# A ring of 20 slots instead of 10 for gathered node rows and edge indices in a graph layer

### What does this kernel compute?

```python
x, y = h[src], h[dst]
c = w_comp[etype]                                   # 86 relations, 16 bases
xb = jnp.einsum('ei,bio->ebo', x, weight)
msg = jnp.einsum('eb,ebo->eo', c, xb)
x_hat = x @ A1_w.T + A1_b
y_hat = y @ A2_w.T + A2_b + rel_emb[etype]
a = jnp.tanh(relu(jnp.sum(x_hat * y_hat, axis=-1) / scale))
nei = segment_sum(a[:, None] * msg, dst)
curr = h[src[last_e]] @ self_loop_weight            # last edge of each node
h_new = where(in_deg > 0, nei + curr, 0)
out = layernorm(h + relu(h_new))
```

### What does the change do?

`SLOTS` goes from 10 to 20. With it the first 20 groups are gathered from `src`, 20 reloads of `f_meta` are issued ahead of the first row loads, and the written-out turns and the loop body hold 20 groups: the loop has 11 turns instead of 24, the end 21 groups instead of 11. The row and `q` loads keep their ring of 5 and their distance to the group in work, so their index is rewritten. `w_ps`, the edge weights, lies in PSUM in both kernels.

```diff
-    SLOTS = 10
+    SLOTS = 20
     RS = 5
...
-    assert SLOTS == 2 * RS and NHALF == 2 * NG - 1 and N == NPART * NT == GC * NT and E == GC * GN and N % ZB == 0 and NT % QB == 0 and NT % HB == 0
+    assert SLOTS % RS == 0 and SLOTS % 2 == 0 and NHALF == 2 * NG - 1 and N == NPART * NT == GC * NT and E == GC * GN and N % ZB == 0 and NT % QB == 0 and NT % HB == 0
...
                         sp.wait_ge(u_ready, i * (SLOTS * 2) + (k + 1 - SLOTS) * 2).then_inc(sp_turn, 1)
                         load_meta(g, k % SLOTS)
-                        load_rows(g - RS, k % RS)
-                        load_q(g - RS, k % RS)
+                        load_rows(g - SLOTS + RS, k % RS)
+                        load_q(g - SLOTS + RS, k % RS)
 
                 with sp.Fori(1, TURNS) as i:
                     turn(i, SLOTS)
                 turn(TURNS, ENDG)
-                for g in range(NG - RS, NG):
+                for g in range(NG - SLOTS + RS, NG):
                     sp.wait_ge(u_ready, (g - RS + 1) * 2)
                     load_rows(g, g % RS)
                     load_q(g, g % RS)
```

### What does the profiler show before the change?

How to read it: one execution, slowest core, us unless ns; L and a number is a source line. 1 busy time by engine, 2 the same in 40 slices (tenths; PEclk the granted TensorE clock), 3 DMA queues, 4 the chain that set the end, 5 groups by cost and what they waited for, 6 DMA issues and landing times.

```text
span 2101.4 us, 62586 instructions
## 1 busy us (share of the span) xinstructions
PE 1748.5 (83%) x21319; PEld 1095.6 (52%) x21319; DVE 1531.4 (73%) x2963; ACT 566.8 (27%) x1867; POOL 1498.7 (71%) x1583
## 2 busy tenths in 40 slices
PE   2019899989998999999899989999988888888886
PEld 2005555555555555555555555555555555555555
DVE  3127777777777777777777777777777777777774
ACT  1212222222222222222222222222222222222221
POOL 7407777777777777777777777777777777777761
PEclk9559999999999999999999999999999999999996
DMA  2223333333333333333333333343333333333320
GB/s 76 87 64 65 65 64 61 64 65 62 61 65 63 62 62 65 63 61 64 64 63 61 65 64 62 62 65 63 61 61 61 61 61 61 61 61 61 62 41 31
DMA packets 229577, 130.95 MB, mean 62 GB/s; under 512 B 146904, under 2 KB 227766, under 8 KB 229193
## 3 DMA queue, kind: packets, MB, share of 16 engines
q1 hardware_dynamic: 177956, 102.12, 20.2%
q0 software_dynamic: 50016, 25.71, 13.2%
q10 hardware_dynamic: 1566, 2.62, 0.3%
HBM read 123.75 MB, written 6.53 MB: 62 GB/s over the span
## 4 chain that ended last, share of the span: by engine, by line
POOL 53%; issue 19%; PE 16%; DVE 4%; DMA 2%; another core or an unknown queue 2%; SPq 2%; DVEq 0%; POOLq 0%; ACT 0%
POOL f_x L421 53%; PE ps L660 6%; DVE f_u L866 3%; PE ps L678 3%; DMA acc<-in_edge_type 2%; PE ps L638 2%; PE ps L670 2%; PE ps L640 1%; PE ps L730 1%; PE ps L679 1%; SPq L333 1%; PE ps L648 1%; SPq L322 0%; SPq L351 0%
## 5 line engine op out<-in xcount | busy, mean ns | idle before, releaser
L421 POOL DMA_INDIRECT f_x<-in_x,f_meta x1503 | 1426.7, 949 | 535.3 <-issue 454.4
L660 PE MATMUL ps<-f_u,f_s 128*64 128x272 f32 x6252 | 891.6, 405 | 196.4 <-DVE f_u L866 196.4
L866 DVE TENSOR_TENSOR f_u<-ps,f_x 128x1088 f32<-128x1088 f32 (+1 forms) x783 | 984.9, 1286 | 16.0
L660 PEld LDWEIGHTS ps<-f_u,f_s 128*64 128x64 f32 x6252 | 382.1, 136 | 513.6 <-DVE f_u L866 293.7
L638 PE MATMUL ps<-rel,f_rT 86*128 86x49 bf16 x4698 | 275.5, 186 | 104.4 <-DVE f_rT L834 104.4
L529 ACT COPY f_zs<-ps 128x272 f32<-128x272 f32 x522 | 175.9, 389 | 605.2 <-PE ps L660 604.4
L880 DVE TENSOR_TENSOR acc<-acc,ps 32x64 f32 x521 | 112.0, 215 | 298.2 <-PE ps L679 288.0
L638 PEld LDWEIGHTS ps<-rel,f_rT 86*128 86x128 bf16 x4698 | 244.6, 104 | 116.7 <-DVE f_rT L834 104.5
L521 ACT CAST f_s<-ps 128x192 f32<-128x192 bf16 x522 | 141.1, 322 | 576.2 <-PE ps L648 576.2
L678 PE MATMUL ps<-f_zts,wf 128*32 128x128 f32 x2088 | 276.9, 276 | 0.8 <-ACT f_zts L536 0.8
L640 PE MATMUL ps<-f_q,f_dT 128*128 128x33 bf16 x4698 | 268.1, 178 | 0.0
(11 more groups left out here) (91 smaller groups left out, 650.5 us busy)
## 6 DMA issues: line engine op xcount, KB each, us to landing
f_row<-edge_window_row SPq DMA_DIRECT2D x261, 192.0 KB
f_typ<-edge_relation SPq DMA_DIRECT2D x261, 129.0 KB
f_x<-in_x,f_meta POOLq DMA_INDIRECT x1503
f_q<-q_table SPq DMA_DIRECT2D x522, 12.4 KB
f_meta<-edge_meta SPq DMA_DIRECT2D x261, 6.0 KB, 1.7
q_table<-q ACTq DMA_DIRECT2D x2, 870.1 KB
edge_meta<-acc SPq DMA_DIRECT2D x1, 1566.0 KB
out<-qr SPq DMA_DIRECT2D x5, 312.5 KB
```

The source lines that it names most:

```text
L421: return nc.gpsimd.indirect_dma_start(into, None, table, bass.IndirectOffsetOnAxis(ap=index, axis=0))
L660: last = nc.tensor.matmul(z_ps[k % 2][h][w:w + WIN, 0:HALF], f_s[:, k % 2, c, :], fu2[:, k % 2, c, h * HALF:(h + 1) * HALF], start=(pair = ...
L866: last = nc.vector.tensor_tensor(fu[:, k % 2, chunks], w_ps[k % 2][:, chunks, :].rearrange("p c (b o) -> p c b o", o=1).broadcast_to([P, h ...
```

### What were the times without the change?

| What | Value |
|---|---|
| median of 3 runs | 2105.88 us (2104.09 to 2107.29) |
| the profiled execution: time, span | 2103.21 us, 2101.4 us |
| PE busy (matmul) | 1748.5 us, 83% |
| DVE busy | 1531.4 us, 73% |
| POOL busy | 1498.7 us, 71%; 1426.7 of it in L421, 1503 gathers of 949 ns |
| ACT busy | 566.8 us, 27% |
| chain that ended last | POOL 53%, issue 19%, PE 16%, DVE 4% |
| instruction queues q8 and q14 | 0.36 MB and 0.14 MB |
| first `f_prod` after 140 us, last one | 150.9 us, 2047.7 us |

### What was predicted before the run?

The prediction took gathers at 7.49 us a group, against 7.23 for the vector and tensor engines, to bound the loop once their lead ran out. Sum: 2105.9 - 20.4 + 7.0 + 1.5 = 2094 us, range 2084 to 2109.

### What happened to the run time?

Change in run time: +1.6%.

The kernel got slower: 2141.01 us against 2106.31 us, ratio 1.0163 with a 95% interval of 1.0143 to 1.0183.

The account below looks back on a forecast made before the run.

Parts of the forecast that it names:

- Gathers fall behind by 0.27 us a group, and ten more slots end the waits for them: Edge loop: GpSimd gathers at 7.49 us a group against 7.23; 20 slots add 72 us of lead, ending 77 waits.
- The gain: Edge loop: the last 77 groups go at 7.23 instead of 7.49 us, 20.4 us less in the sum.
- The rate in the first 184 groups stays: Edge loop: the groups before the old lead of gathers ran out keep their pace, at no change in time.
- the strongest way to the other side: Edge loop: the doubled body no longer stays fetched, each turn stalls, about 2134 us; slower was given 0.15.
- The price of a stall: Edge loop: each of eleven turns stalls for half a group, 3.6 us, if the doubled body no longer stays fetched.
- The later start: Ahead of the loop: 20 index loads before the first row loads add 7.0 us, 60 gathers beside the table stores 1.5.

### Why was the prediction wrong?

**The main cause.** The kernel got slower because the loop body, written out for 20 groups instead of ten, is fetched again at every turn, and VectorE and TensorE stand still at each jump back for it. With the old ring of ten slots and only the bodies of TensorE, ScalarE and VectorE lengthened to 20 groups, the kernel took 2127.81 us against 2103.68, and its loop 1918.1 us against the changed kernel's 1921.9. With the ring of 20 and all three bodies back at ten groups it took 2092.73 us. So the longer code costs 43.9 us of loop (1921.9 less the 1878.0 of that kernel): 30.5 us go when the bodies of TensorE and ScalarE alone are short, and 13.4 us more with VectorE's. The jump alone isn't the cause: with bodies of ten groups the loop jumps back 23 times and neither engine stands.

**Gathers fall behind by 0.27 us a group, and ten more slots end the waits for them: right.** In the changed kernel VectorE never waits for rows, against 77 times before. The size 0.27 holds where GpSimd alone sets the pace (74.94 us for ten groups); while the lead was being spent, the chain of the kernel before has ten groups of gathers every 75.4 us (520.96 to 596.36), so 0.31 us a group behind, and the ten added slots sufficed all the same. The gain was put at 20.4 us; with short bodies the loop is 1878.0 us against 1896.8 before, 18.8 us less. In the changed kernel the fetch stalls, 43.9 us, took this back more than twice over.

**"The rate in the first 184 groups stays": the step that failed.** The prediction took the pace of 7.23 us a group over to the new loop, where a group took 7.39. It named the refetch as the strongest way to the other side, but held the 0.5 MB that the instruction queues moved in the kernel before for a sign against it. That number says only that bodies of ten groups stay fetched; it says nothing of bodies twice as long. After the change TensorE's instruction queue, q8, moved 3.13 MB instead of 0.36. In 880 us of the loop, 119 groups or 5.95 turns at 7.392 us, it moved 1.46 MB, which is 0.245 MB a turn, and ten groups are by estimate half of that, 0.12 MB.

Between 0.12 MB, which stayed through the 24 loop turns of before, and 0.245 MB, which is fetched in every turn, lies the room that TensorE has. The Trainium skill, "Runtime: NRT & Kernel Launch", section on instruction fetch mechanics, gives TensorE 128 KiB of instruction memory and most other engines 32 KiB, filled in blocks of 16 KiB, and says that a taken branch waits for a fetch when its target isn't in the current window of two pages. The trace agrees with the sizes for TensorE: 128 KiB lies between the two bodies, and q8's packets are 16.4 KB (3.13 MB / 191). It doesn't agree with the window of two pages: a body of 0.12 MB is over seven such packets long, and the kernel before jumped back to its start 23 times without a stop, with no packet in 880 us. For VectorE, whose fetches are in q14, the trace agrees in the size and not in the block: the bodies' fetches, 0.34 MB in 5.96 turns of the kernel with the old ring and long bodies, are 0.057 MB a turn and 0.028 MB for ten groups, with 32 KiB between, but q14's packets are 8.2 KB (1.32 MB / 161).

**The price of a stall: close, by luck.** The refetch was priced at half a group, 3.6 us a turn, 2134 us in all; no row stood behind the half. Measured, 43.9 us over 11 loop turns are 4.0 us each, or 4.4 us for each of the ten jumps back. Part of TensorE's share is its clock: in one turn it stood for 3.42 us, and in the 5 us behind that it was granted a clock of 0.50 (1.2 GHz, the lower level), and eight scatter matmuls took 2.08 instead of 1.14 us. With TensorE's body short the granted clock is 1.00 in every 200 us stretch from 300 to 1100 us, where the changed kernel shows 0.98 to 0.99.

**The later start: right in kind, too small.** Twenty index loads instead of ten ahead of the first row loads, and 60 gathers beside the table stores, were put at 8.5 us; the first group came 12.5 us later. With the ring of 20 and short bodies it came 8.4 us later, so the forecast fits the ring better than the changed kernel. The loads cost 5.2 us (7.0 was forecast); issued behind the row loads they brought the start forward by 5.7 us. The wait for the stores took 2.2 us longer (1.5 was forecast for this, without a row behind it), and 1.2 us longer with short bodies (47.04 against 45.83). The rest was not in the sum: 1.5 us behind the index loads, and 3.6 us that were lost before the stores' wait began. The three kernels with 20 slots and shorter bodies lose at most 1.3 us at the load of the edge types, where the changed kernel loses 4.2, so most of the 3.6 us isn't the ring's. One execution of each kernel was profiled, and where the rest of the 3.6 us comes from stays open.

**The sum with what the runs showed.** Head +12.5, waits for rows -18.8, TensorE's refetch +30.5, VectorE's +13.4: +37.6 us, which is how much later VectorE starts the last group (2085.3 against 2047.7). The three loop terms are differences of the same loop times, so their sum has to come out; what tests them is that each came with its own waits and packets.

### What carries over to other kernels?

A ring whose slot numbers are written into the code ties its depth to the length of the loop body, and a body that no longer stays fetched is paid at every turn, here with 4.4 us for each jump back. Compare the bytes of the instruction queues inside a stretch of the loop: none means that the body stays, but leaves open how near the limit it is; bytes that grow with the turns mean a refetch, and where it costs time it shows as "issue" waits one turn apart. Keep the body short on the engines that don't index the ring, let the others take the slot from a register, and issue early only the loads that the first group needs. With this done, the ring of 20 took 2086.71 and 2089.5 us here, against 2103.68 with the ring of ten.

### What was not expected of the hardware?

- Instruction fetch has a step, not a slope: TensorE's q8 moved 0 bytes in 880 us with a body of about 0.12 MB, and 1.46 MB with one of 0.245 MB, which is about what 20 groups moved at their first run (0.21 MB in 145 us of the kernel before). So the body is loaded again as a whole, or nearly so, and not only its excess.
- VectorE's stall of up to 2.4 us a turn came ahead of TensorE's of up to 3.4 us, within the same two groups; together with the slower matmuls they cost 5.1 us in the turn shown.
- The refetching that is left with the bodies of TensorE, ScalarE and VectorE short, 0.29 MB in 880 us, cost nothing visible. It is the sync queue's or GpSimd's, which both work groups ahead; that this hides it is argued, not shown.
